# The turns of the main part of an attention kernel take banks from the scores' ring and stand at six places of a batch

## The diff under test

In the main part of each stream the turns no longer take banks of the ring of the maxima but of the three score banks: scores and turns get places in one common order, and each waits until the user three places before it has been emptied, by an exponential, by another ScalarE copy or by VectorE. The odd bank more falls away there. Before and after the main part the turns stay in the ring of four. The places move too: the turn a of the batch just attended goes to step 2 of the group before, proj to step 0; k stands beside qs, v beside ks, and for feed-forward batches k and v stand in the group r = 1 instead of r = 2. Renamed fields and the readers of a turn's bank (`bank_of`) follow. The last hunks, which only rename, are left out.

```diff
-Turn = namedtuple("Turn", "first end engine done")
+Turn = namedtuple("Turn", "place width end engine done scored")
...
+        self.filled, self.scores, self.score_release = 0, [], []
...
             for kt in range(QT):
                 if n + AHEAD < self.last:
                     self.put([("max", n + AHEAD, kt, j) for j in range(J)])
+                for j in range(J):
+                    self.scores.append(len(self.score_release))
+                    self.score_release.append(("exp", len(self.scores)))
                 self.group(n, kt)
...
+    def put_scored(self, names):
+
+        for name in names:
+            engine = CONSUMER[name[0]]
+            self.done[engine] += 1
+            self.filled += 1
+            self.turns[name] = Turn(len(self.score_release), 1, self.filled, engine, self.done[engine], True)
+            self.score_release.append((engine, self.done[engine]))
...
         if kt == 0 and self.ranked(n) is not None:
             names += [("rank", self.ranked(n))]
-        if self.attended(n) is not None:
+        merged = 0 <= n < self.last
+        if merged and kt == 2 and self.attended(n + 1) is not None and n + 1 < self.last:
+            names += [("a", self.attended(n + 1))]
+        if self.attended(n) is not None and not merged:
             names += [("a" if kt == 0 else "proj", self.attended(n))]
+        elif self.attended(n) is not None and kt == 0:
+            names += [("proj", self.attended(n))]
         if self.renormed(n) is not None:
             names += [("n" if kt == 0 else "gate", self.renormed(n))]
         if r == 0 and self.has((n + 8) // G):
             names += [("z" if kt == 0 else "q", (n + 8) // G)]
         if r == 1 and self.has((n + 7) // G) and not self.ffn((n + 7) // G):
-            names += [("qs" if kt == 0 else "k", (n + 7) // G)]
-        if r == 2 and self.has((n + 6) // G):
+            names += [("qs", (n + 7) // G)] * (kt == 0) + [("k", (n + 7) // G)] * (kt == 2 * (not merged))
+        if r == 1 and merged and self.has((n + 7) // G) and self.ffn((n + 7) // G):
+            names += [("v" if kt else "k", (n + 7) // G)]
+        if r == 2 and merged and self.has((n + 6) // G) and not self.ffn((n + 6) // G) and kt == 0:
+            names += [("ks", (n + 6) // G), ("v", (n + 6) // G)]
+        if r == 2 and not merged and self.has((n + 6) // G):
             b = (n + 6) // G
             names += [("v" if kt else "k" if self.ffn(b) else "ks", b)]
...
         self.groups[n, kt] = names
-        self.put(names)
+        if 0 <= n < self.last:
+            self.put_scored(names)
+        else:
+            self.put(names)
...
+        def bank_of(*name):
+
+            t = turns[name]
+            return scp[t.place % EXPS] if t.scored else ring[t.place % RING]
...
+            def emptied(engine, done):
+                pe.wait_ge({"dve": s.freed, "act": s.evacuated, "exp": s.probs}[engine], done)
+
             def bank_for(*name):
                 t = turns[name]
-                for u in range(t.first, t.end):
-                    if u >= RING:
-                        engine, done = plan.release[u - RING]
-                        pe.wait_ge(s.freed if engine == "dve" else s.evacuated, done)
-                return ring[t.first % RING]
+                if t.scored:
+                    if t.place >= EXPS:
+                        emptied(*plan.score_release[t.place - EXPS])
+                else:
+                    for u in range(t.place, t.place + t.width):
+                        if u >= RING:
+                            emptied(*plan.release[u - RING])
+                return bank_of(*name)
...
             def score(n, kt, j):
                 x = (n * QT + kt) * J + (j ^ 1)
-                wait(pe, s.probs, x - EXPS + 1)
-                nc.tensor.matmul(scp[x % EXPS][:, :], k4[parts(j), n % SLOTS, j // 2, kt * P:(kt + 1) * P],
+                place = plan.scores[x]
+                if place >= EXPS:
+                    emptied(*plan.score_release[place - EXPS])
+                nc.tensor.matmul(scp[place % EXPS][:, :], k4[parts(j), n % SLOTS, j // 2, kt * P:(kt + 1) * P],
                                  q4[parts(j), n % SLOTS, j // 2, :], start=True, stop=True).then_inc(s.scores, 1)
```

More of the change, by code:

```diff
@@ L344, in put @@
             engine = CONSUMER[name[0]]
-            first = len(self.release)
+            place = len(self.release)
             self.done[engine] += width
-            self.turns[name] = Turn(first, first + width, engine, self.done[engine])
+            self.filled += width
+            self.turns[name] = Turn(place, width, self.filled, engine, self.done[engine], False)
             self.release += [(engine, self.done[engine])] * width
+    def put_scored(self, names):
[5 more added lines that the diff above has]
+            self.score_release.append((engine, self.done[engine]))
     def maxima(self, n):
@@ L840, in tensor @@
         def tensor(pe):
+            def emptied(engine, done):
+                pe.wait_ge({"dve": s.freed, "act": s.evacuated, "exp": s.probs}[engine], done)
             def bank_for(*name):
                 t = turns[name]
-                for u in range(t.first, t.end):
-                    if u >= RING:
-                        engine, done = plan.release[u - RING]
-                        pe.wait_ge(s.freed if engine == "dve" else s.evacuated, done)
-                return ring[t.first % RING]
+                if t.scored:
[6 more added lines that the diff above has]
+                return bank_of(*name)
             def fill(ins, *name):
-                t = turns[name]
-                ins.then_inc(s.filled, t.end - t.first)
+                ins.then_inc(s.filled, turns[name].width)
             def max_score(n, qt, j):
@@ L1069, in evacuated @@
                 t = turns[name]
-                ins.then_inc(s.evacuated, t.end - t.first)
+                ins.then_inc(s.evacuated, t.width)
             def copy_out(n):
@@ L1150, in group @@
                     filled(act, kind, i)
-                    bank = ring[turns[kind, i].first % RING]
+                    bank = bank_of(kind, i)
                     if kind == "z":
@@ L1221, in main @@
                             act.wait_ge(s.scores, x + 1)
-                            nc.scalar.activation(prob[:, kt, j ^ 1, :], scp[x % EXPS][:, :], ACT.Exp,
+                            nc.scalar.activation(prob[:, kt, j ^ 1, :], scp[plan.scores[x] % EXPS][:, :], ACT.Exp,
                                                  scale=SCALE).then_inc(s.probs, 1)
@@ L1241, in freed @@
                 t = turns[name]
-                ins.then_inc(s.freed, t.end - t.first)
+                ins.then_inc(s.freed, t.width)
             def take_max(n, qt, half):
                 j = 2 * half
-                u = turns["max", n, qt, j].first
+                u = turns["max", n, qt, j].place
                 filled(dve, "max", n, qt, j + 1)
@@ L1267, in copy_rows @@
                 if n:
-                    bank = ring[turns["rows", n].first % RING]
+                    bank = bank_of("rows", n)
                     filled(dve, "rows", n)
@@ L1280, in normalise @@
                 filled(dve, "out", n)
-                turned = ring[turns["out", n].first % RING].rearrange("p (t j r) -> p t j r", t=QT, j=J)
+                turned = bank_of("out", n).rearrange("p (t j r) -> p t j r", t=QT, j=J)
                 rec = cols(c.recip, n // 2 % 2 * 2 * QT * J, 2 * QT * J).rearrange("p (t j o) -> p t j o", t=QT, j=J)
@@ L1295, in add_gate_bias @@
                 i = f - first_ffn
-                bank = ring[turns["gate", f].first % RING]
+                bank = bank_of("gate", f)
                 ins = nc.vector.tensor_tensor(
```

## The program it belongs to

```python
def _msa(x, w_qkv, w_proj):
    ...
    attn = jnp.einsum('bhnd,bhmd->bhnm', q, k) * (1.0 / np.sqrt(DK))
    attn = jax.nn.softmax(attn, axis=-1)
    y = jnp.einsum('bhnm,bhmd->bhnd', attn, v)
    y = y.transpose(0, 2, 1, 3).reshape(b, n, d)
    return y @ w_proj

def _L0_ffn_ref(x, ...):
    x = x + _msa(_layernorm(x, ln1_w, ln1_b), w_qkv, w_proj)
    x = x + _moe_mlp(_layernorm(x, ln2_w, ln2_b), gate_w, gate_b, w1, w2)
    return x

x = x + 0.5 * _L0_ffn_ref(_layernorm(x, axis=-1), ...)
x = x + _L0_attn_ref(_layernorm(x, axis=-1), ...)   # rotary q and k, 4 KV heads repeated to 16
x = x + 0.5 * _L0_ffn_ref(_layernorm(x, axis=-1), ...)
```

## Baseline

| | us |
|---|---|
| median of 3 runs (1511.31 to 1519.72) | 1511.82 |
| the profiled execution, its own time | 1510.16 |
| its span | 1508.4 |
| TensorE matmuls busy | 1380.0 (91%) |
| VectorE busy | 1175.6 (78%) |
| ScalarE busy | 1102.2 (73%) |
| GpSimd busy | 645.4 (43%) |
| maxima reduced, VectorE, line 1251, 768 of 1222 ns | 924.1 |
| exponentials, ScalarE, line 1222, 1536 of 598 ns | 829.4 |

### Profiler output for the unedited kernel

The page is one execution under the profiler, slowest core; times in us unless marked ns, Lnnn a source line. Parts: engine busy times, 40 slices in busy tenths (PEclk is TensorE's granted clock), DMA queues, the critical chain, the costliest instruction groups (busy, mean ns, idle before and its releaser), DMA issues.

```text
span 1508.4 us, 34954 instructions
## 1 busy us (share of the span) xinstructions
PE 1380.0 (91%) x12036; PEld 671.3 (45%) x12036; DVE 1175.6 (78%) x1898; ACT 1102.2 (73%) x2124; POOL 645.4 (43%) x983
## 2 busy tenths in 40 slices
PE   3899999999999997999999999999999999999995
PEld 1333333333338883333333333333333344334895
DVE  6888889888855347888888888888888888894541
ACT  2488877787785563888888888787878777777553
POOL 5223245542226683544464353223334543313753
PEclk8799999999999996999999999999999999999998
DMA  3544433432102425432333233332333333211234
GB/s 93 159 139 112 116 102 99 114 94 85 45 24 60 120 76 164 109 83 69 97 96 83 69 105 89 96 89 77 92 91 85 83 92 102 62 39 38 77 104 120
DMA packets 101485, 137.57 MB, mean 91 GB/s; under 512 B 29792, under 2 KB 72160, under 8 KB 101312
## 3 DMA queue, kind: packets, MB, share of 16 engines
q1 hardware_dynamic: 70768, 85.69, 19.2%
q0 software_dynamic: 24256, 45.31, 12.3%
q10 hardware_dynamic: 6288, 4.34, 1.0%
HBM read 79.05 MB, written 53.51 MB: 88 GB/s over the span
## 4 chain that ended last, share of the span: by engine, by line
PE 58%; DVE 29%; issue 7%; DMA 2%; POOL 2%; ACT 1%; SPq 1%; DVEq 0%; POOLq 0%; ACTq 0%
DVE maxima L1251 25%; PE banks L884 15%; PE banks L871 12%; PE banks L855 11%; PE banks L1610 4%; PE banks L1619 4%; PE banks L912 4%; PE banks L938 2%; PE banks L894 2%; PE banks L919 1%; DVE stats L1329 1%; PE banks L954 1%; DVE split L1259 1%; DMA by_token<-work 1%; POOL sorted_x L704 1%
## 5 line engine op out<-in xcount | busy, mean ns | idle before, releaser
L1251 DVE TENSOR_REDUCE maxima<-banks 128x2 f32<-128x1024 f32 x768 | 924.1, 1222 | 157.3 <-PE banks L855 148.5
L1222 ACT ACTIVATE work<-banks 128x512 f32<-128x512 f32 x1536 | 829.4, 598 | 156.5 <-PE banks L871 141.8
L855 PE MATMUL banks<-K,Q 64*128 64x512 f32 x1536 | 570.1, 461 | 44.4 <-DVE maxima L1251 35.8
L871 PE MATMUL banks<-Q,K 64*128 64x512 f32 x1536 | 567.6, 451 | 0.5
L884 PE MATMUL banks<-work,V 128*18 128x256 f32 x6144 | 482.6, 386 | 1.5 <-ACT work L1222 0.8
L855 PEld LDWEIGHTS banks<-K,Q 64*128 64x128 f32 x1536 | 228.8, 190 | 199.3 <-DVE maxima L1251 136.1
L871 PEld LDWEIGHTS banks<-Q,K 64*128 64x128 f32 x1536 | 229.3, 186 | 177.8 <-ACT work L1222 134.3
L884 PEld LDWEIGHTS banks<-work,V 128*18 128x18 f32 x6144 | 103.4, 96 | 276.1 <-issue 201.6
L723 POOL TENSOR_TENSOR lo<-full,hi 128x512 fp32r<-128x512 f32 x40 | 51.1, 1276 | 246.9 <-ACT hi L1097 145.1
L1619 PE MATMUL banks<-w,work 128*128 x736 | 100.7, 281 | 0.6 <-ACT work L1653 0.6
L1673 DVE COPY work<-w 128x512 f32 x88 | 43.8, 498 | 70.7 <-PE banks L1610 58.0
(11 more groups left out here) (193 smaller groups left out, 1262.2 us busy)
## 6 DMA issues: line engine op xcount, KB each, us to landing
Q<-q_scratch SPq DMA_DIRECT2D x188, 128.0 KB, 2.6
K<-k_scratch SPq DMA_DIRECT2D x376, 64.0 KB, 2.4
Q<-zero_rows SPq DMA_DIRECT2D x182, 64.0 KB, 2.2
q_scratch<-hi POOLq DMA_DIRECT2D x40, 256.0 KB, 4.7
q_scratch<-lo POOLq DMA_DIRECT2D x40, 256.0 KB, 6.9
k_scratch<-hi POOLq DMA_DIRECT2D x20, 256.0 KB, 4.5
k_scratch<-lo POOLq DMA_DIRECT2D x20, 256.0 KB, 6.1
work<-sorted_x SPq DMA_DIRECT2D x76, 66.0 KB, 1.9
```

What stands on the lines that cost most here:

```text
L855: fill(nc.tensor.matmul(bank, q4[parts(j), n % SLOTS, j // 2, qt * P:(qt + 1) * P], k4[parts(j), n % SLOTS, j // 2, :], start=True, stop=T ...
L871: nc.tensor.matmul(scp[x % EXPS][:, :], k4[parts(j), n % SLOTS, j // 2, kt * P:(kt + 1) * P], q4[parts(j), n % SLOTS, j // 2, :], start=Tr ...
L1222: nc.scalar.activation(prob[:, kt, j ^ 1, :], scp[x % EXPS][:, :], ACT.Exp, scale=SCALE).then_inc(s.probs, 1)
L1251: nc.vector.tensor_reduce(c.maxima[:, at:at + 9:8], c.banks[:, k * S:(k + 2) * S].rearrange("p (m n) -> p m n", m=2), AX.X, ALU.max).then_ ...
```

## Measured

The kernel now needs 1.9% less time.

The changed kernel takes 1483.55 us (median, 1480.26 to 1485.43) beside 1511.56 us (1507.31 to 1519.72) of the kernel before: a ratio of 0.9809, with a 95% interval of 0.9788 to 0.983, or 28 us less.

The account below looks back on a forecast made before the run. TensorE was taken to bound the main part, with its idle time to win. Its 24.2 us of waits in 660 scale to 40 us; 60% returned is 25 us, giving 1487 us, range 1462 to 1518.

Parts of the forecast that it names:

- the places (eight to six) are a side matter that makes thicker breaks: Main part: moving turns from eight places to six makes fewer but thicker breaks, up to three or four turns in a row.
- the gain is a wait for VectorE in the ring of the maxima: Main part: with turns out of this four-bank ring both pairs stay with the maxima; 25 us returned.
- any turn costs, because even a single one takes a pair: Ring of the maxima: even a single turn takes a pair, so the next maxima wait for the pair just reduced.
- its 0.76 us of waiting: After the row copy at 618.35, TensorE's first maximum behind the rows was said to wait 0.76 us for VectorE.
- VectorE drains at the turns, 72.9 us of 660: After turns VectorE stands until its maxima banks are filled: 72.9 us lost in 660, in 114 waits.
- a score that waits for a copy costs little: Score banks: scores wait for a copy already behind ScalarE's exponentials, or for VectorE's rows, 0.27 us, behind the same reductions.
- TensorE's idle share, some 50 us, is all there is to win; main parts of 1,100 us: Main parts, about 1,100 us: TensorE's idle time, about 4 to 5%, is what can be had, about 50 us.
- 24.2 us of listed waits in 660 are 40 us, and 60% of them come back: TensorE's direct waits, 13.0 + 11.2 us, are 3.7% of 660, 40 us over the main parts; 60% returned gives 25 us.
- the other side: 144 places that stall 0.5 us each, 1544 us: Slower case, chance 0.18: three banks too few, each place stalls TensorE 0.5 us on copies; 72 us less 40, about 1544.
- 40 us as returned: TensorE's direct waits scaled to the main parts, which the slower case subtracts from its 72 us of stalls.

## Looking back

### Why the prediction came out right, and what it had wrong

**Forecast and outcome.** The forecast was 1487 us (1462 to 1518), faster. Measured were 1483.55 us beside 1511.56 us, a ratio of 0.9809 (0.9788 to 0.983). The forecast saw the right wait, but had wrong which turns cause it, and its size was in part luck.

**Main cause.** The transposed row maxima (rows), a turn of 0.27 us once in each group, no longer takes a bank of the ring in which VectorE reduces the maxima. A kernel with the new places in which this one kind of turn took a score bank and all others stayed in the old ring took 1479.6 us, a ratio of 0.98 (0.9765 to 0.9835): the whole gain. With all turns at the new places in the old ring it took 1518.32 us, so the bank of this one kind of turn is worth 38 us there, and giving the others score banks as well (1483.55 us) added nothing. No run moved it alone at the old places. In the kernel before, TensorE waited 13.0 us in 660 for a running reduction just to do this transposition; in the changed kernel that wait has no line.

**Forecast: the places (eight to six) are a side matter that makes thicker breaks.** Right. The new banks at the old eight places gave 1482.18 us, 0.9822 (0.9794 to 0.9849), no different from the whole change. (Feed-forward batches keep a seventh place, so the plans have 162 places and not 144, and no more than three turns stand together.)

**Forecast: the gain is a wait for VectorE in the ring of the maxima.** Right. With each reduction cut from 1222 to 691 ns, by leaving half of its columns out, the kernel before took 1437.81 us and the changed one 1437.32 us: no difference is left.

**Forecast: any turn costs, because even a single one takes a pair.** This step was wrong. With the turns that ScalarE empties moved to the score banks and those that VectorE empties left, the time was 1513.07 us, 1.0021 (1.0006 to 1.0037); the other way round 1477.63 us, 0.9793 (0.977 to 0.9817). Pairs are taken at six places of a batch in both, but for the gates. So it is not the pair as such that costs. The row from which the forecast took its 0.76 us of waiting is that of a weight load (PEld). The matmuls at the same place of the kernel before were busy meanwhile with a projection, and the first maximum waited for nothing:

```profile
617.45 0.27 PE L862 MATMUL banks<-ident,split 128*32 128x128 f32 x1
...
617.57 1.10 PE L912 MATMUL banks<-zT,wqk_rot 128*128 128x512 f32 x2
...
618.60 0.50 PE L855 MATMUL banks<-K,Q 64*128 64x512 f32 x1
```

ScalarE's turns take TensorE 0.6 to 1.1 us each, often two together, which covers much of the 1.22 us of the reduction that the next maxima wait for. The transposition of 0.27 us covers next to nothing. Where it stood alone and was moved to a score bank the next maxima started 1.05 us sooner (median); where an output projection of 1.1 us stood behind it, 0.26 us sooner. This is read from the timelines of kernels at the new places and was not tested by itself. That the short turn stands ahead of all else at its place, and that it comes at the step at which VectorE is latest, may matter as well, but is not shown: with it in the old ring behind ScalarE's turns the kernel took 1516.34 us, no less than ahead of them (1513.07). With it in a score bank, putting ScalarE's turns first cost 15 us (1477.63 to 1492.5 us), but also made VectorE wait for the transposition (20.3 us in 660).

**Forecast: VectorE drains at the turns, 72.9 us of 660.** That sum was not what the change returned: with every turn out of the ring VectorE still waited 66.3 us for its maxima. What went were TensorE's own waits for reductions, from 24.2 to 1.8 us.

The Trainium skill, PSUM — Partial Sum Buffer, section "Engine vs sequencer instructions", says that the queues of ScalarE and VectorE are strictly first in, first out, and that matmuls start in program order. The traces agree: with the row maxima's turn in the old ring TensorE stood 1.02 us before a transposition of 0.27 us, and the scores behind it, whose banks ScalarE had emptied, came only after it, so that ScalarE idled for 1.74 us. The same page, under "PSUM bank collisions raise a hardware error", has software guard PSUM by bank and quadrant of 32 partitions, or more simply by bank, and not by address. The transposition writes 32 partitions and 128 columns of a bank of which VectorE reads all 128 partitions, so it has to wait by that rule; it would also overwrite scores whose maxima are not yet taken. No run here shows what happens without that guard.

**Forecast: a score that waits for a copy costs little.** Right in size. From 620 to 1280 us scores waited 5.4 + 0.9 us for VectorE's copies on TensorE's matmuls, new waits, where 24.2 us of waits for reductions had shrunk to 1.8. The kernel that left ScalarE's turns in the old ring was no slower than the changed one (0.9793 and 0.9809, the intervals overlap), so moving those turns brought nothing either way.

**Forecast: TensorE's idle share, some 50 us, is all there is to win; main parts of 1,100 us.** Too small. The main parts last 1191 us, and with fast reductions the kernel before fell by 75 us (from 1512.49 to 1437.81), where the change brought 28. In the profiled executions the span fell by 66.0 us (1508.4 to 1442.4): TensorE's idle time by 52.2 us, as forecast, and its busy time, for the same 12,036 matmuls, by 13.8 us (1380.0 to 1366.2). That part the forecast could not see.

**Forecast: 24.2 us of listed waits in 660 are 40 us, and 60% of them come back.** It hit 28 us in part by luck. The 60% had no wait behind it that was measured, and listed waits do not add up to time. The kernel with rows alone in the score banks still had 7.6 + 7.3 + 2.8 + 1.9 = 19.6 us of TensorE's waits for reductions in the same 660 us, where the kernel before had 24.2 and 1.4 us more ahead of out. Over 1191 us that is a difference of 11 us, and 31 were measured; the other way, the changed kernel lost nearly all of these waits and was no faster.

**Forecast, the other side: 144 places that stall 0.5 us each, 1544 us.** It did not come: TensorE's new waits in the score ring were 5.4 + 0.9 us in 660. Its sum also counts 40 us as returned beside "nothing gained"; with nothing gained 72 us more would be 1584 us.

### What to carry to other kernels

When two rings of banks are near balance, look for the shortest user of the busier ring: moving a matmul of 0.27 us per group out of it was worth as much as moving everything. Ask of each turn what it waits for when it is filled, and whether it or work beside it is long enough to cover the wait of those behind it, not only how many banks it holds. Read the matmul's own row for a wait, and not that of its weight load. To learn what a coupling costs in all, shorten the suspected engine's work; here idle time and listed waits understated it.

### What was not expected of the hardware

TensorE's busy time in a profile is not fixed by its work. The same 12,036 matmuls were 1380.0 us busy in the kernel before, 1387.5 us in the changed one, 1368.7 us in the one with rows alone in the score banks, and 1366.2 and 1362.2 us with the reductions halved in the first two. The granted clock over the span was 0.975, 0.979, 0.978, 0.974 and 0.980, which does not order them. So the changed kernel lost 37.2 us of idle time and gained 7.5 us of busy time, while the one with rows alone, as fast within the noise, lost only 17.3 us of idle time and 11.3 us of busy time. Some of what VectorE's reductions cost TensorE thus stands in its busy time; in which matmuls is not shown.
